# Four tile sums moved from the attention's preparation into the slots of the experts before it

## The diff under test

The sums of tiles 4 to 7, with their loads, leave the attention and are put into the first experts, whose sums now start at slot 62 instead of 66 and are eight instead of four: slots 62, 64, 66, 68, 70, 72, 74 and 76. The last pair's gated product is in slot 72. Nothing else changes.

```diff
@@ attention
-            sums = {-1: {9: 4, 16: 5, 26: 6, 30: 7}, 0: {1: 8, 3: 9, 13: 10, 28: 11}, 1: {13: 12, 23: 13, 27: 14, 31: 15}}
+            sums = {0: {1: 8, 3: 9, 13: 10, 28: 11}, 1: {13: 12, 23: 13, 27: 14, 31: 15}}
@@ attention, sync
-            for t in range(TT, NT):
+            for t in range(2 * TT, NT):
@@ program
         def sums_at(u, last):
 
-            first, count = (62, NT) if last else (66, TT)
+            first, count = (62, NT) if last else (62, 2 * TT)
             at = u - first
             if at >= 0 and at % 2 == 0 and at // 2 < count:
                 yield at // 2
```

## The program it belongs to

```python
x = x + attn_a(layernorm(x))   # chunked linear attention, 16 heads of 16
x = x + ffn(layernorm(x))      # the first experts
x = x + attn_b(layernorm(x))   # softmax attention over 512 tokens, 16 query and 4 key/value heads
x = x + ffn(layernorm(x))      # the second experts, same weights
return x

def ffn(x):                    # 32 experts, top 8, cut at a summed share of 0.8
    combine = shares_of_top_experts(softmax(x @ gate_weight.T))
    for w_gu, w_d, ce in experts:
        g, u = split(x @ w_gu.T, 2)          # 96 each
        out += (silu(g) * u) @ w_d.T * ce
    return out
```

## Baseline

| | |
|---|---|
| median of the runs | 1306.05 us |
| the profiled execution | 1308.88 us |
| its span | 1307.1 us |
| PE busy | 927.0 us (71%) |
| DVE busy | 584.1 us (45%) |
| ACT busy | 543.3 us (42%) |
| POOL busy | 641.9 us (49%) |
| folds of the sums, L1312 on DVE | 96, 66.2 us, 690 ns each |
| scatters of results, L1295 on POOL | 288, 285.7 us, 992 ns each |

### One profiled run, no edit

One profiled execution on the slowest core, in us unless ns is written; L12 is line 12 of the kernel. 1 busy time (PEld: TensorE's weight loads), 2 busy tenths in 40 slices (PEclk: granted clock), 3 DMA queues, 4 the chain that ended last, 5 costly groups with the idle time before them and its releaser, 6 DMA issues. The chain is left out here.

```text
span 1307.1 us, 20646 instructions
## 1 busy us (share of the span) xinstructions
PE 927.0 (71%) x5504; PEld 687.5 (53%) x5504; DVE 584.1 (45%) x2104; ACT 543.3 (42%) x1088; POOL 641.9 (49%) x636
## 2 busy tenths in 40 slices
PE   6999888426636888887498989674576278887850
PEld 4666565215526777776333534332365267777740
DVE  4567858542601222226864776535126012222365
ACT  5243566203303444444377766553133034444430
POOL 2657487865565555551710013535445655555560
PEclk9999999758857999998688989887579589999995
DMA  9700021225455655454320011242254466555566
GB/s 350 267 1 1 16 81 72 86 100 184 140 190 189 214 167 173 150 181 153 98 106 29 29 49 46 92 179 90 76 181 158 171 208 200 168 171 168 184 210 230
DMA packets 93231, 181.64 MB, mean 139 GB/s; under 512 B 18985, under 2 KB 73788, under 8 KB 92736
## 3 DMA queue, kind: packets, MB, share of 16 engines
q1 hardware_dynamic: 68544, 114.19, 27.6%
q0 software_dynamic: 24576, 66.13, 13.9%
HBM read 96.34 MB, written 92.27 MB: 144 GB/s over the span
## 5 line engine op out<-in xcount | busy, mean ns | idle before, releaser
L1295 POOL DMA_INDIRECT result_rows<-ys,result_slots x288 | 285.7, 992 | 238.5 <-ACT ys L1508 132.8
L981 POOL DMA_INDIRECT expert_rows<-route_rows,index x224 | 223.7, 999 | 113.8 <-issue 98.6
L1946 ACT ACTIVATE b_probs<-ps 128x1024 f32<-128x1024 f32 x128 | 128.3, 1031 | 71.3 <-PE ps L1795 40.9
L1447 PE MATMUL ps<-w_gu,f_xts 128*128 x576 | 113.9, 343 | 32.4 <-ACT f_xts L1490 19.8
L1447 PE MATMUL ps<-w_gu,g_xts 128*128 x576 | 111.8, 339 | 31.4 <-ACT g_xts L1490 22.9
L1540 DVE SCALAR_TENSOR_TENSOR f_h<-ps,f_xs,f_gate 128x96 f32<-128x96 f32 x144 | 39.2, 313 | 193.7 <-ACT f_gate L1497 109.2
L1540 DVE SCALAR_TENSOR_TENSOR g_h<-ps,g_xs,g_gate 128x96 f32<-128x96 f32 x144 | 39.1, 313 | 183.8 <-ACT g_gate L1497 125.5
L1447 PEld LDWEIGHTS ps<-w_gu,f_xts 128*128 128x128 f32 x576 | 97.9, 200 | 36.5 <-issue 36.3
L1447 PEld LDWEIGHTS ps<-w_gu,g_xts 128*128 128x128 f32 x576 | 96.2, 198 | 35.1 <-issue 34.9
L1807 PE MATMUL ps<-b_probs,b_v_pad 128*32 128x512 f32 x512 | 80.1, 702 | 15.3 <-issue 9.0
L1508 ACT COPY ys<-ps 128x512 f32<-128x512 f32 x144 | 85.0, 590 | 1.9 <-PE ps L1466 1.8
(11 more groups left out here) (362 smaller groups left out, 1914.4 us busy)
## 6 DMA issues: line engine op xcount, KB each, us to landing
parts<-result_rows SPq DMA_DIRECT2D x32, 896.0 KB
f_xs<-expert_rows SPq DMA_DIRECT2D x144, 160.0 KB
g_xs<-expert_rows SPq DMA_DIRECT2D x144, 160.0 KB
expert_rows<-pad_rows SPq DMA_DIRECT2D x64, 160.0 KB
w_gu<-in_Wgu SPq DMA_DIRECT2D x1, 6144.0 KB, 17.6
expert_rows<-pad_rows SPq DMA_DIRECT2D x1, 5120.0 KB, 40.7
result_rows<-ys,result_slots POOLq DMA_INDIRECT x288
f_w_d<-in_Wdown SPq DMA_DIRECT2D x1, 4096.0 KB, 30.2
```

The source lines that it names most:

```text
L981: self.nc.gpsimd.indirect_dma_start(xs, bass.IndirectOffsetOnAxis(self.index[:, f, t, r:r + 1].bitcast(U32), 0), self.x_rows(f)[:, t, :], ...
L1295: self.nc.gpsimd.indirect_dma_start(self.y_dram, bass.IndirectOffsetOnAxis(self.slots[:, i, j:j + 1].bitcast(U32), 0), self.ys[:, i, j, :] ...
L1447: ins = nc.tensor.matmul(ps[:, bank_gu[u % 2], j * GU:(j + 1) * GU], xts[:, u % 2, o:o + P], w_gu[:, k, bass.ds(experts[j] * GU, GU)], sta ...
L1946: nc.scalar.activation(probs[:, u % RING, :, :], ps[:, 2 * (u % 2):2 * (u % 2) + 2, :], ACT.Exp, scale=float(HD) ** -0.5).then_inc(exp_don ...
```

## Measured

New time over old: 1.0039, so close to no change.

The changed kernel takes 1310.86 us (median of 35 runs) against 1306.18 us for the kernel before in the same rounds (35 runs). The ratio is 1.0039 with a 95% interval of 1.0022 to 1.0055, so the change costs 5.1 us (0.0039 x 1306.18), with 2.9 to 7.2 us as the interval; the two medians are 4.7 us apart. The profiled execution has a span of 1313.1 us against 1307.1 us.

The account below looks back on a forecast made before the run. The prediction took the hand-over from the first experts to the attention, with nothing to spare on VectorE after the last pair, as the bound: 1306.05 + 7.7 + 0.5 - 1.2 = 1313 us, range 1309 to 1317.

Parts of the forecast that it names:

- The late border: Hand-over from the first experts to the attention: sums of slots 72, 74 and 76 end VectorE's work 7.7 us later.
- the step that nothing is to spare on VectorE at the end: End of the first experts: VectorE and TensorE now finish together, leaving VectorE no spare time after the last pair.
- Sums among the pairs: First experts, slots 62 to 70: sums between gated products, where VectorE is mostly idle, cost 0.5 us in all.
- the step that sums fit into VectorE's idle time: First experts, slots 62 to 70: VectorE is mostly idle between gated products, so sums there cost only 0.5 us.
- What the preparation gives back: Attention's preparation: without the two late sums, which delay the last copy of k, perhaps 1.2 us less.
- The two early sums: Attention's preparation: hidden, since the normalisation waits for GpSimd, in its scatters until 635.37; moving them gains nothing.
- The way to "not slower": Attention's preparation: its whole chain, scatters and turns, runs some 8 us shorter, repaying the later border; near 1305 us.

## Looking back

### Why the prediction was right in time and where its terms were off

The main cause is shown: the kernel is slower by what VectorE still has to do behind the last expert pair, while the barrier to the attention waits for it. Two sums more than before and one wait for a load stand there, and the attention's first instruction comes 11.48 us after the last gated product instead of 4.83 us, 6.65 us more; the kernel is 5.1 us slower (2.9 to 7.2). With the same eight sums started at slot 58, so that none of the additional ones is left behind, the kernel is at 0.9994 of the time before (0.9973 to 1.0015); started at slot 66, with four behind besides the one in slot 72, at 1.0103 (1.0062 to 1.0143), or 13.4 us slower, where the trace shows 14.1 us more at the border.

Point by point:

- **The late border.** The forecast read the tail off the second experts, which already ran this schedule, 10.2 us from the slot 72 sum's start to the end of the last one, and put 7.7 us on the border. The pattern came out: two sums more, the second of them behind a wait. The term was 1.0 us too large. The tail took 9.7 us (605.84 to 615.53), since the wait for the load was 1.98 us and not 2.56 us. And the forecast took the difference from VectorE's end at 610.45, while the block before was held until ScalarE's last copy at 610.90: both kernels start the attention 1.33 us after the later of VectorE's end and ScalarE's. That second error is one of reading: the row of that copy was there, and the step that nothing is to spare on VectorE at the end passed over 0.45 us.
- **Sums among the pairs, 0.5 us.** No run shows a price of this size, or excludes it. The stretch from the product in slot 62 to the one in slot 72 took 27.8 us before with three sums in it, 29.4 us after with five, and 30.6 us with three again in the kernel that leaves four others out. The first part of it, slots 62 to 66, took 13.2 us with the two sums that are new there; in kernels without them it took 11.3, 14.0 and 14.4 us. So the pairs' own scatter hides a price of 0.5 us, and with eight sums from slot 58 on the whole kernel is not measurably slower (at most 2.0 us by its interval). This agrees with the step that sums fit into VectorE's idle time.
- **What the preparation gives back, 1.2 us.** Right in kind, too large in size: the first logits came 1.5 us sooner, the first exponential only 0.74 us, because ScalarE's table load (1.28 us), which used to end before the logits, now ends after them. With the four sums left out altogether the first exponential came 0.8 us sooner, and the kernel stood at 1.0007 (0.9976 to 1.0037); with the eight sums started at slot 58 or 66 it came 0.4 us sooner. So the traces put the give-back at 0.4 to 0.8 us, to the first exponential, and no run's time shows it. The two early sums were hidden behind GpSimd's scatters, as forecast: with only those two moved to the experts, the first logits came at 40.35 us after the attention's first instruction, against 39.98 us.
- **The way to "not slower"**, a preparation 8 us shorter as the sums and loads leave it, did not come: GpSimd reached its power for the normalisation 22.93 us after the attention's first instruction, against 23.14 us, since its 14 scatters ahead of it set that time and the sums did not.

With the measured terms the sum is 6.65 - 0.74 = 5.9 us, inside the measured 2.9 to 7.2 us; the forecast's 7.0 us (7.7 + 0.5 - 1.2) lies inside too, near its upper end. Part of that is luck, as the give-back, put 0.5 us too high, covered half of what the late border was put too high. The outcome that the forecast held likeliest, slower by over 0.5% at a chance of 0.57, did not come: the measured 0.39% lies within 0.5%, which had been given 0.38.

The load that VectorE waits for behind the last pair shows how far a transfer is overlapped. Its issue is held until the slot 72 sum frees one of two buffers, at 608.46, and VectorE starts on it at 612.92, 4.5 us later, of which 2.5 us are covered by the sum between. The Trainium skill, "DMA: Bandwidth & Descriptors", under "Rules for kernel authors", says to issue a transfer early and to wait for it late, so that its fixed cost overlaps with work; the trace agrees: of the changed kernel's sums in the first experts from slot 62 on, only the one with no pair's work between issue and use shows a wait for its load, 1.98 us. "Perfetto Trace Analysis" of the Trainium skill, under "Optimization Strategy", reads a gap that repeats as a possible sign of too few buffers; with four sums behind the last pair the waits are 2.27, 0.33 and 1.59 us, which fits. A third buffer was not tried.

### What to carry to other kernels

Work that fills an engine's gaps can be free only up to the last slot that has gaps. What is queued behind it, ahead of a barrier, costs its full time with its waits, so count from the last slot backwards when moving such work: here four slots earlier turned a loss of 5 us into none that could be measured. What the emptied stage gives back is what its own chain was waiting for, and here GpSimd and ScalarE held that chain, so emptying VectorE brought the first exponential forward by under 1 us.

### What the runs showed that had not been expected

The stretch from the gated product of slot 62 to that of slot 72 took between 27.8 and 31.3 us in the profiled executions, with no order by the number of sums in them: 27.8 us (three sums, before), 30.6 us (three, four others left out), 31.1 us (three, eight sums from slot 66), 29.4 us (five, changed), 29.8 us (five, eight sums from slot 58), 31.3 us (five, six sums from slot 62). Stages that no kernel touched scatter too, and a profiled execution need not be a typical one: that of the kernel with the sums from slot 58, with a span of 1312.2 us and a time of 1313.99 us, was the slowest of its 12 runs, whose median is 1302.15 us. A difference of 5 us can't be read from two spans here; it was read from one border in each trace and from the ratio of many runs.
